# A six-part perceiver on one core: query projection inside the state space stage, room for two pieces of scores in the top-k stage, and chunked stage boundaries

## What was changed

The stage `cross_queries` goes; its LayerNorm, transposes, query products and weight split are spread over the state space stage, with buffers that this stage uses at other times (queries staged in `left[1]`, stored to DRAM, and read back into `qT`). The products of the second half of the convolution kernel go to four strips of partitions, and ScalarE and VectorE copy half of them each. In the top-k stage the scores tile grows by two pieces: the first two pieces of an odd head have their own place, are copied a head ahead, and their maxima are taken right after the selection. The feed-forward and causal stages transpose by chunks; scale and shift of the LayerNorm are applied in the copy out of PSUM; the causal stage's two LayerNorms in a row are one pass with a folded factor; the feed-forward's end goes by token tile.

```diff
+    def fold(self, dve, link, turn=1):
+        dve.wait_ge(self.std_ready, turn)
+        link(dve.reciprocal(self.rstd[:, :], self.std[:, :]))
+        link(dve.tensor_tensor(self.again[:, :], self.rstd[:, :], self.rstd[:, :], ALU.mult))
+        link(dve.tensor_tensor(self.again[:, :], self.again[:, :], self.mv[:, :, 1], ALU.mult))
+        dve.tensor_scalar(self.std[:, :], self.again[:, :], EPS, None, ALU.add).then_inc(self.var_ready, 1)
+    def normalise_folded(self, dve, link, src, dst, turn):
+        dve.wait_ge(self.std_ready, turn)
+        link(dve.reciprocal(self.again[:, :], self.std[:, :]))
+        link(dve.tensor_tensor(self.rstd[:, :], self.rstd[:, :], self.again[:, :], ALU.mult))
+        for t in range(NT):
+            ins = dve.tensor_scalar(dst[:, t, :], src[:, t, :], self.mv[:, t, 0:1], self.rstd[:, t:t + 1],
+                                    ALU.subtract, ALU.mult)
+        return ins
+def transpose_chunks(pe, ps, src, ident, turned):
+    for c in range(DC):
+        for t in range(NT):
+            ins = pe.transpose(ps[:, c, t * P:(t + 1) * P], src[:, t, c * P:(c + 1) * P], ident[:, :])
+        ins.then_inc(turned, 1)
...
-def cross_queries(nc, io, X, ident, wk, wv, qT):
...
 # state_space_spectrum: sync
+            sp.dma_start(wq, io["L0_w_q"].rearrange("(c p) n -> p c n", p=P)).then_inc(wq_loaded, 16)
...
+            sp.wait_ge(q_out, PAIRS)
+            sp.dma_start(q_dram, staged).then_inc(q_stored, 16)
...
+            sp.wait_ge(k_done, HD // DG)
+            sp.dma_start(w32[0]..., io["L0_w_k"]...).then_inc(w_loaded[0], 16)
+            sp.wait_ge(q_stored, 16)
+            sp.dma_start(qT[:, :, :], q_dram).then_inc(q_back, 16)
...
+            sp.wait_ge(factors, 4)
+            sp.dma_start(w32[1]..., io["L0_w_v"]...).then_inc(w_loaded[1], 16)
 # scalar
+            ln.root(act)
             act.wait_ge(loaded, 16 * 6)
             act.activation(dt[:, :], logdt[:, :], ACT.Exp).then_inc(dt_ready, 1)
+            for c in range(DC):
+                act.wait_ge(y_turned, c + 1)
+                act.copy(YT[:, c, :], ps[:, c, :]).then_inc(yT_ready, 1)
...
+            for n in range(3):
+                take_queries(n)
...
             for g in range(4, NDG):
-                take_k(g)
+                take_k_half(g)
+            act.wait_ge(factors, 4)
+            for k, part in enumerate((x_wk, x_wv)):
+                act.wait_ge(w_loaded[k], 16)
+                act.copy(part[:, 0, :, :], w32[k]...).then_inc(w_high, 1)
 # vector
+            ln.stats(dve, link, X)
+            ln.normalise(dve, link, X, Y).then_inc(y_ready, 1)
             dve.wait_ge(loaded, 16 * 6)
...
+            for g in range(4, NDG):
+                dve.wait_ge(k_done, g + 1)
+                for e in range(2, 4):
+                    for c in range(4):
+                        ins = dve.tensor_copy(K[SR * c:SR * (c + 1), ...][:, e, :, :, :],
+                                              ps[SR * e:SR * (e + 1), 2 * (g % 2):2 * (g % 2) + 2, :]...)
+                ins.then_inc(k_out_high, 1)
+            for k, part in enumerate((x_wk, x_wv)):
+                dve.wait_ge(w_loaded[k], 16)
+                dve.wait_ge(w_high, k + 1)
+                dve.tensor_tensor(part[:, 1, :, :], w32[k]..., part[:, 0, :, :], ALU.subtract)
             take_spectrum(1)
 # tensor
+            pe.wait_ge(y_ready, 1)
+            transpose_chunks(pe, ps, Y, ident, y_turned)
+            def queries(n):
+                for c in range(DC):
+                    ins = pe.matmul(ps[:, q_bank(n), :], wq[:, c, n * P:(n + 1) * P], YT[:, c, :],
+                                    start=(c == 0), stop=(c == DC - 1))
+                ins.then_inc(q_done, 1)
+            pe.wait_ge(yT_ready, DC)
+            pe.wait_ge(wq_loaded, 16)
+            for n in range(3):
+                queries(n)
             pe.wait_ge(both_ready, 1)
             # 16 transposes of both
             ins.then_inc(turned, 1)
+            queries(3)
...
-            for b in range(9):
+            for b in range(2):
+                project_keys(b)
+            pe.wait_ge(par_ready, 2)
+            for n in range(4, PAIRS):
+                queries(n)
+            for b in range(2, 9):
                 project_keys(b)
...
-                        ins = pe.matmul(ps[0:SR, 2 * u + d // 32, (d % 32) * SL:(d % 32 + 1) * SL],
-                                        right[h][:, :, e], left[h][:, :, e], start=True, stop=True)
+                        rows = slice(SR * (d % 4), SR * (d % 4 + 1)) if h else slice(0, SR)
+                        ins = pe.matmul(ps[rows, 2 * u + d // 32, (d % 32) * SL:(d % 32 + 1) * SL],
+                                        right[h][:, :, e], left[h][:, :, e], start=True, stop=True, skip_group_check=True)
 # topk_context
-        S = ph.sb("scores", [P, G])
+        S = ph.sb("scores", [P, G + 2 * GW])
+        def place(h, g):
+            return G + g * GW if h % 2 and g < 2 else g * GW
 # scalar
-            def out_scores(r, g):
+            def out_scores(r, h, g):
                 act.wait_ge(s_done, NG * r + g + 1)
-                act.wait_ge(masked, NG * r + g + 1)
-                act.copy(S[:, g * GW:(g + 1) * GW], ps[:, 2 * (g % 2):2 * (g % 2) + 2, :]).then_inc(s_out, 1)
+                if g > 1:
+                    act.wait_ge(masked, NG * r + g + 1)
+                else:
+                    act.wait_ge(masked, NG * r + g + 1 - NG)
+                act.copy(S[:, place(h, g):place(h, g) + GW], ps[:, 2 * (g % 2):2 * (g % 2) + 2, :]).then_inc(s_out, 1)
...
+                if ahead:
+                    if h == KH - 2:
+                        take_queries(tt + 1)
+                    for g in range(2):
+                        out_scores(r + 2, h, g)
 # vector
             def stage(tt, h, last):
                 r = KH * tt + h
-                select(r)
+                select(r, h)
+                if not last:
+                    for g in range(2):
+                        candidates(r + 1, h + 1, g)
                 for g in range(NG):
                     mask(tt, h, g)
-                    if g and not last:
-                        candidates(r + 1, g - 1)
+                    if g > 2 and not last:
+                        candidates(r + 1, h + 1, g - 1)
                 if not last:
-                    link(candidates(r + 1, NG - 1))
+                    link(candidates(r + 1, h + 1, NG - 1))
 # cross_ffn: vector
-            link(ln.normalise(dve, link, xt, Y, 1))
-            dve.wait_ge(row_loaded, 16 * 6)
-            link(dve.tensor_tensor(Y[:, :, :], Y[:, :, :], over_tokens(rows["g_ffn"]), ALU.mult))
-            dve.tensor_tensor(Y[:, :, :], Y[:, :, :], over_tokens(rows["b_ffn"]), ALU.add).then_inc(y_ready, 1)
-            dve.wait_ge(turned, 1)
-            dve.tensor_copy(YT[:, :, :], ps[:, 0:4, :]).then_inc(yT_ready, 1)
+            ln.normalise(dve, link, xt, Y, 1).then_inc(y_ready, 1)
+            dve.wait_ge(col_loaded, 16 * 3)
+            for c in range(DC):
+                dve.wait_ge(turned, c + 1)
+                dve.tensor_scalar(YT[:, c, :], ps[:, c, :], cols["g_ffn"][:, c:c + 1], cols["b_ffn"][:, c:c + 1],
+                                  ALU.mult, ALU.add).then_inc(yT_ready, 1)
+            dve.wait_ge(row_loaded, 16 * 3)
+            dve.tensor_tensor(X[:, :, :], X[:, :, :], over_tokens(rows["b_out"]), ALU.add)
...
                 link(dve.tensor_tensor(xt[:, t, :], ps[:, t, :], xt[:, t, :], ALU.add))
-            ln.stats(dve, link, xt)
-            link(ln.normalise(dve, link, xt, Y, 2))
-            link(dve.tensor_tensor(Y[:, :, :], Y[:, :, :], over_tokens(rows["g_out"]), ALU.mult))
-            link(dve.tensor_tensor(Y[:, :, :], Y[:, :, :], over_tokens(rows["b_out"]), ALU.add))
-            dve.tensor_tensor(X[:, :, :], X[:, :, :], Y[:, :, :], ALU.add)
+                link(dve.bn_stats(ln.bn[:, t, :], xt[:, t, :]))
+                link(dve.bn_aggr(ln.mv[:, t, :], ln.bn[:, t, :]))
+                dve.tensor_scalar(ln.std[:, t:t + 1], ln.mv[:, t, 1:2], EPS, None, ALU.add).then_inc(ln.var_ready, 1)
+                dve.wait_ge(ln.std_ready, t + 2)
+                link(dve.reciprocal(ln.rstd[:, t:t + 1], ln.std[:, t:t + 1]))
+                link(dve.tensor_scalar(Y[:, t, :], xt[:, t, :], ln.mv[:, t, 0:1], ln.rstd[:, t:t + 1],
+                                       ALU.subtract, ALU.mult))
+                link(dve.tensor_tensor(Y[:, t, :], Y[:, t, :], rows["g_out"][:, :], ALU.mult))
+                dve.tensor_tensor(X[:, t, :], X[:, t, :], Y[:, t, :], ALU.add)
 # causal_attention: vector
             ln.stats(dve, link, X)
-            link(ln.normalise(dve, link, X, Y, 1))
-            ln.stats(dve, link, Y)
-            link(ln.normalise(dve, link, Y, Y, 2))
+            ln.fold(dve, link, 1)
+            ln.normalise_folded(dve, link, X, Y, 2).then_inc(y_ready, 1)
+            # scale and shift in the copy by chunks, as in cross_ffn
```

(72 more changed lines are left out.)

165 lines of the change are left out of this document (115 added, 50 removed).

## What the kernel has to compute

```python
x = x + xattn(_layernorm(x), ctx)          # 16 heads of 64: softmax(q k^T / 8) v, w_out, b_out
x = x + kl_attention(_layernorm(x))        # softmax(-KL) of the tokens' softmaxes
x = x + bitlinear_ffn(_layernorm(x))       # ternary weights, 512 -> 2048 -> 512
x = x + film_block(_layernorm(x), ctx)     # see below
x = x + causal_attention(_layernorm(x))    # 16 heads, on _layernorm(x, ln_w, ln_b)
x = x + experts(_layernorm(x))             # shared expert and 32 routed ones, top 1

def film_block(x_text, x_vision):
    scores = Q K^T / sqrt(32)              # 4 heads, 512 x 8192
    topv, topi = top_k(scores, 32); attn_mean = mean over heads of the scattered softmax(topv)
    c_t = (attn_mean @ (x_vision @ Wv)) * text_mask
    x = layernorm(x_text, g_norm_in, b_norm_in) * (1 + gate * scale_in(c_t)) + gate * shift_in(c_t)
    y = s4d(x)                             # K = 2 Re(dC exp(dtA l)), convolution by FFT of 2L, D_skip
    xt = x_text + y * (1 + gate * scale_out(c_t)) + gate * shift_out(c_t)
    xt = xt + gelu(layernorm(xt, g_ffn, b_ffn) @ W1 + b1) @ W2 + b2
    return layernorm(xt, g_norm_out, b_norm_out)
```

## Where the time went without the edit

| what | us |
|---|---|
| median of 3 runs (lowest, highest) | 3747.19 (3744.49, 3750.26) |
| the profiled execution's own time | 3747.58 |
| its span | 3745.8 |
| PE busy | 3198.0 (85%) |
| DVE (VectorE) busy | 2407.5 (64%) |
| ACT (ScalarE) busy | 1822.2 (49%) |
| POOL (GpSimd) busy | 279.9 (7%) |

### One profiled run, no edit

One profiled execution on the slowest core, in us unless ns is written; L12 is line 12 of the kernel. 1 busy time (PEld: TensorE's weight loads), 2 busy tenths in 40 slices (PEclk: granted clock), 3 DMA queues, 4 the chain that ended last, 5 costly groups with the idle time before them and its releaser, 6 DMA issues. The chain is left out here.

```text
span 3745.8 us, 67889 instructions
## 1 busy us (share of the span) xinstructions
PE 3198.0 (85%) x24194; PEld 1790.5 (48%) x24194; DVE 2407.5 (64%) x3743; ACT 1822.2 (49%) x2454; POOL 279.9 (7%) x171
## 2 busy tenths in 40 slices
PE   3778999999999999999984688778788869889998
PEld 1563565656565656565652333333343434444433
DVE  7935878787978787888865677877634133521222
ACT  5514767676768676767642356656500102401111
POOL 1200000000000000000000023523500000000000
PEclk7668999999999999999997787777799979989999
DMA  4533313040404041312230143333450220068998
GB/s 137 177 112 112 96 46 117 26 136 7 155 0 145 17 128 34 110 53 92 71 115 14 48 133 110 122 130 119 133 213 10 94 105 0 4 246 314 402 402 328
DMA packets 148242, 451.01 MB, mean 120 GB/s; under 512 B 16940, under 2 KB 37933, under 8 KB 146677
## 3 DMA queue, kind: packets, MB, share of 16 engines
q1 hardware_dynamic: 145908, 444.53, 33.9%
q0 software_dynamic: 2176, 4.33, 0.4%
HBM read 408.83 MB, written 20.05 MB: 114 GB/s over the span
## 5 line engine op out<-in xcount | busy, mean ns | idle before, releaser
L706 DVE TENSOR_TENSOR xh_prob_low<-xh_prob 128x1024 bf16<-128x1024 f32 x512 | 625.6, 1225 | 178.3 <-ACT xh_prob L600 178.3
L600 ACT ACTIVATE xh_prob<-xh_ps 128x1024 f32<-128x1024 f32 x512 | 522.9, 1024 | 272.8 <-PE xh_ps L506 260.9
L503 PE MATMUL xh_ps<-xh_v_parts,xh_prob 128*128 (+1 forms) x4096 | 422.0, 220 | 0.3 <-DVE xh_prob_low L706 0.3
L506 PE MATMUL xh_ps<-xh_v_parts,xh_prob_low 128*128 (+1 forms) x4096 | 409.0, 192 | 0.0
L491 PE MATMUL xh_ps<-xh_q_high,xh_k_parts 128*128 128x512 bf16 x1024 | 389.2, 380 | 14.4 <-ACT xh_q_low_max L593 10.2
L503 PEld LDWEIGHTS xh_ps<-xh_v_parts,xh_prob 128*128 128x128 bf16 x4096 | 367.9, 97 | 57.9 <-DVE xh_prob_low L706 0.4
L506 PEld LDWEIGHTS xh_ps<-xh_v_parts,xh_prob_low 128*128 128x128 bf16 x4096 | 362.1, 98 | 57.5
L493 PE MATMUL xh_ps<-xh_q_low_max,xh_k_high_one 128*128 128x512 bf16 x1024 | 389.0, 380 | 0.0
L575 ACT CAST xh_prob<-xh_ps 128x1024 bf16<-128x1024 f32 x384 | 375.7, 1014 | 27.1 <-PE xh_ps L482 22.2
L445 PE MATMUL xh_ps<-xh_ctx,xw_wk 128*128 128x512 bf16 x1152 | 277.3, 387 | 38.3 <-DVE xh_k_parts L652 27.4
L460 PEld LDWEIGHTS xh_ps<-xw_wv,xh_ctx 128*128 128x128 bf16 x4608 | 266.6, 100 | 54.2 <-issue 54.2
(11 more groups left out here) (456 smaller groups left out, 4307.2 us busy)
## 6 DMA issues: line engine op xcount, KB each, us to landing
xh_ctx<-ctx_parts SPq DMA_DIRECT2D x132, 768.0 KB, 4.3
tk_ctx<-ctxN SPq DMA_DIRECT2D x80, 768.0 KB, 4.3
moe_wg<-E_rg SPq DMA_DIRECT2D x24, 2048.0 KB, 22.6
moe_wu<-E_ru SPq DMA_DIRECT2D x24, 2048.0 KB, 19.0
moe_wd<-E_rd SPq DMA_DIRECT2D x24, 2048.0 KB, 21.7
tk_keys<-topk_keys SPq DMA_DIRECT2D x132, 132.0 KB
xh_k_high_one<-xh_k_parts SPq DMA_DIRECT2D x256, 64.0 KB, 2.0
ssm_context<-ctxT SPq DMA_DIRECT2D x16, 768.0 KB, 5.7
```

The lines of the kernel that those rows point to most:

```text
L503: pe.matmul(ps[:, b, at:at + 2 * XE + 1], phigh[u][:, h, t * P:(t + 1) * P], vv[:, gt, h, 0:2 * XE + 1], start=(first and at == 0), stop=F ...
L506: ins = pe.matmul(ps[:, b, at + XE:at + 2 * XE + 1], plow[u][:, h, t * P:(t + 1) * P], vv[:, gt, h, XE:2 * XE + 1], start=False, stop=last ...
L600: act.activation(prob[u][:, :, :], ps[:, 2 + 2 * (u % 2):4 + 2 * (u % 2), :], ACT.Exp, scale=XSCALE).then_inc(p_ready, 1)
L706: dve.tensor_tensor(plow[u][:, :, :], prob[u][:, :, :], phigh[u], ALU.subtract).then_inc(p_low, 1)
```

## Expected

Barriers end each stage, so time taken out of a stage's chain comes off the whole. Terms 39 + 12 + 11 + 9 + 12 = 83 us gave 3664 us, range 3640 to 3692.

## On the chip

Change in run time: -2.4%.

The kernel after takes 3656.53 us (median of 3 runs, 3654.97 to 3662.31) against 3747.19 before: the ratio is 0.9762 (95% interval 0.9748 to 0.9776), 90.7 us less.

The account below looks back on a forecast made before the run.

Parts of the forecast that it names:

- The query stage, 43.5 us, less 4 for its work moved into the state space stage: 39: Query stage: its 43.5 us disappear; work moved into the state space stage is charged 4 us, so -39.
- The charge of 4: State space stage: 4 us charged because three queries ahead of the transposes may hold these up.
- The strips counted as nothing: State space stage: strips for half of the convolution kernel's products were counted as worth nothing.
- Top-k, 1.3 us less for each of 15 heads, 7 lost at the turned sums: 12: Top-k: maxima fill the first exponent wait, 1.3 us less per head; turned sums delay scores copied ahead, 7 lost: -12.
- Feed-forward, 11 us at the front and 9 at the end: Feed-forward: chunked copy with scale and shift brings first product 11 us forward; end needs 5 of 14 us: -9.
- causal attention 12: Causal attention: copy comes 19.7 us after the start; folded second LayerNorm and chunks take away about 12.
- Slower, if the scores copied ahead came late in every head: Top-k: late first exponent, about 6 us in 15 heads, plus 10 us PE stall: some 3770 us; slower 0.03.

## Afterwards

### Why the total came out near the forecast while three of its terms did not

The main cause is the query stage that no longer exists. It lasted 43.5 us on the path; put back alone into the kernel after it costs 45.4 us (3701.93 against 3656.53). Second come the two boundaries: both put back alone, 3692.54 us, 36.0 more, of which the stages themselves show 31.1. Third is a term that the prediction set at nothing: four strips for half of the convolution kernel's products, 15.5 us of the state space stage. With these products back on one strip, copied by ScalarE alone, and 32 one-column copies in VectorE's program where the shared ones had stood, the kernel took 3673.95 us, 17.4 more. Top-k gave nothing: 637.5 us against 637.0. By the stages of the two traces, 59.7 + 20.7 + 11.4 and half a microsecond here and there make the 91. The three put back one at a time add up to 98.8 us by their medians, and to 92.2 by the stages that they touch; the medians carry a scatter of a few us each.

- *The query stage, 43.5 us, less 4 for its work moved into the state space stage: 39.* The stage was right (its query products are 32 in 8 chains, not 32 chains as forecast). The charge of 4, for queries that hold up the transposes, was not: with the products back on one strip, the state space stage with the queries in it ends at 268.33 us, before it was 269.08. TensorE did the first queries while VectorE made angles (20.34 us of work between 12 and 36 us, where it had 4.38), and VectorE's LayerNorm ran between 6.6 and 12.1 us, when it had stood idle; its own first work starts at 12.04 us, before at 12.00. VectorE's wait for the transposes, feared to grow, shrank from 3.77 to 2.06 us. So the term was 44, not 39.
- *The strips counted as nothing.* This step failed, by 15 us, and the rows against it were there: the 256 products of the half held TensorE for 33.7 us without a gap, and the transform waited for the last copy. Whoever sees 16-column products of 131 ns in the chain and a change that spreads them over the array's columns has to price them. In turn over four strips a product costs 56 ns (64 in 3.60 us), at the same granted clock of 0.50. In runs of eight on a strip it costs 101 ns and the kernel takes 3666.41 us: the change of strip from one product to the next makes 9 of the 15 us. The Trainium skill, "TensorE: Matmul & The Clock Gate", Part 3 (Packing small matmuls), says that products whose outputs lie at PSUM partitions a multiple of 32 apart fall into separate column groups and run in the array at once, 2.38 times as fast for three of them with 512 columns. The trace agrees in kind: from 131 to 56 ns a product is 2.3 times as fast, with four strips and 16 columns.
- The strips could not give more, because the copies became the limit. After the first groups ScalarE and VectorE copy without a gap, each some 3.4 us for its 8 copies of a group, and TensorE waits for them, 2.94 us ahead of the transform; from the first product to the transform 20.0 us pass, where TensorE is busy for 14.07. The Trainium skill, "TensorEngine Tiling (Array Packing)", PSUM Bottleneck, warns that copies out of PSUM may become the bottleneck once packing speeds TensorE up, and advises both engines for them; the trace agrees.
- *Top-k, 1.3 us less for each of 15 heads, 7 lost at the turned sums: 12.* This failed: +0.5 us. The 1.3 did not follow from the forecast's own waits: 3.21 and 0.83 us would become 0.6 and three of 0.9, which is 0.7 less a head, and 4 us in all. Filling VectorE's 3.1 us wait for the first exponent with two pieces' maxima left 1.19 us of it standing, and put four masks in a row, of which three wait 0.83 us each for ScalarE's exponents. In the head read for it (the second of the last tile) VectorE's waits fell from 5.1 us to 4.7 only, of which 0.5 lie inside the selection, where there was no such wait before. Nine heads, the first three of each tile but the first, became 0.4 us shorter on average. The last head of a token tile became longer (38.2 to 39.9 us in the first, 38.3 to 39.8 in the second): there the masks begin the chain to GpSimd's sums and TensorE's turns, and standing behind the maxima they begin it 1.1 us later (in the second tile, GpSimd's first sum 4.35 us after ScalarE's first instruction of the head in place of 3.21). The three heads before it in the first tile took 0.6 to 1.3 us more; with the two maxima moved behind the first two masks they took 0.1 to 0.5 more, so the order has a part in it, and the rest stays open. That move also cures the last head (38.5 in the first tile) but brings a wait of 2.83 us for the first exponent back, and the kernel takes 3655.32 us, the same. Counted alike, VectorE waits 4.7 us in that head in one order and 5.3 in the other, where it waited 5.1 before; the price of a filled wait is what it makes wait next.
- *Feed-forward, 11 us at the front and 9 at the end; causal attention 12.* Right: 20.7 and 11.4. The feed-forward's last sum comes 120.7 us after the start of its stage, where it came after 132.5. From this sum to the next stage 5.1 us are left of 14.0, the chain of one token tile. In causal attention the last wait ahead of the copy is now 1.74 us for the load of the shift.
- *Slower, if the scores copied ahead came late in every head.* That did not happen: when VectorE has done the two pieces' maxima, ScalarE's first exponent is there, and the first mask follows without a wait.

The total was near (3664 against 3656.53) because the misses cancel: 15 us of strips and 5 of the query term that were not foreseen, against 12 us of top-k that did not come. That they nearly cancel is luck.

### What to carry to other kernels

A stage whose work fits into the idle engines of another can be worth its whole length, barrier included, as a 43-us stage was here; ask first whether the work really lies on engines that are idle there. Price every part of a change against the chain it touches, above all a run of small products without a gap, and interleave such products over strips rather than run each strip in turn. When a wait is filled by moving work out of between other steps, count the waits that the moved work used to hide.

### What the runs showed of the hardware that was not expected

The place of code cost more here than the work under test. With 32 instructions fewer in VectorE's program ahead of a loop that was itself unchanged, six turns of that loop began with a wait of 5.4 us that no semaphore ends ("issue"), the queue that fetches instructions moved 82 packets in place of 52, and the cross-attention heads took 1693.9 us in place of 1653.3; with 32 trivial copies put in, all three went back. The Trainium skill, "Runtime: NRT & Kernel Launch", Instruction fetch mechanics, says that an engine holds two pages of instructions, fetched in sequence, and that a taken branch to a target outside them has to fetch it first. That fits a wait at the head of a loop's turn and the added packets; that the wait is such a fetch is argued from this, and where in the program a boundary fell no run here shows. So an experiment that takes instructions away is compared stage by stage, not by its total: by the total alone the strips, worth 15.5 us, would have been priced at 55.7.
